# Another order of the steps of a five-layer tower on one core

**Trace summary.** How to read it: one execution, slowest core, us unless ns; L and a number is a source line. 1 busy time by engine, 2 the same in 40 slices (tenths; PEclk the granted TensorE clock), 3 DMA queues, 4 the chain that set the end, 5 groups by cost and what they waited for, 6 DMA issues and landing times.

```text
span 1453.6 us, 26077 instructions
## 1 busy us (share of the span) xinstructions
PE 1315.8 (91%) x7774; PEld 790.3 (54%) x7774; DVE 1176.7 (81%) x4673; ACT 877.6 (60%) x1734; POOL 819.0 (56%) x977
## 2 busy tenths in 40 slices
...
DMA packets 83934, 90.16 MB, mean 62 GB/s; under 512 B 41938, under 2 KB 44818, under 8 KB 83794
## 3 DMA queue, kind: packets, MB, share of 16 engines
...
q0 software_dynamic: 4096, 4.20, 1.5%
...
## 4 chain that ended last, share of the span: by engine, by line
PE 55%; DVE 20%; POOL 6%; DMA 6%; issue 5%; ACT 2%; SPq 2%; POOLq 0%; DVEq 0%; another core or an unknown queue 0%; ACTq 0%
PE p_y L987 17%; PE p_h L847 11%; PE p_h L848 8%; PE p_a L901 3%; PE p_t L835 3%; DVE z L1154 3%; DVE x L1187 3%; POOL xin L770 3%; DMA wb<-gates 2%; PE p_t L842 2%; DMA gates<-gt 2%; DVE part L1278 1%; PE p_h L886 1%; PE p_a L866 1%; DVE bn L1101 1%
## 5 line engine op out<-in xcount | busy, mean ns | idle before, releaser
L1089 ACT ACTIVATE hid<-p_h,f_b 128x512 f32<-128x512 f32 x768 | 481.8, 685 | 263.5 <-PE p_h L848 260.8
L987 PE MATMUL p_y<-hid,f_w 128*64 128x512 f32 x1536 | 413.9, 619 | 15.9 <-DVE acc L1278 9.5
L824 POOL TENSOR_TENSOR acc<-acc,part 128x512 f32<-128x512 f32 x192 | 251.1, 1309 | 248.8 <-DVE part L1278 213.8
L847 PE MATMUL p_h<-xs,f_w_hi 128*128 128x512 f32 x768 | 338.0, 440 | 5.8 <-ACT hid L1089 3.7
L848 PE MATMUL p_h<-xs,f_w_lo 128*128 128x512 f32 x768 | 304.5, 397 | 0.0
L847 PEld LDWEIGHTS p_h<-xs,f_w_hi 128*128 128x128 f32 x768 | 145.1, 189 | 169.9 <-issue 112.3
L1278 DVE SCALAR_TENSOR_TENSOR part<-p_y,f_b,wb 128x512 f32<-128x512 f32 x192 | 142.1, 740 | 64.6 <-PE p_y L987 63.3
L1154 DVE TENSOR_SCALAR z<-h_ring,st,rs 128x64 f32<-128x64 f32 (+1 forms) x512 | 167.0, 390 | 16.6 <-POOL rs L788 7.7
L848 PEld LDWEIGHTS p_h<-xs,f_w_lo 128*128 128x128 f32 x768 | 146.0, 190 | 19.1
L770 POOL DMA_INDIRECT xin<-in_L_tok_h_q,idx_all x128 | 127.1, 993 | 51.4 <-issue 33.4
L757 POOL TENSOR_TENSOR split<-z,split 128x256 fp32r<-128x256 f32 x128 | 94.6, 744 | 88.1 <-ACT split L1020 82.6
...
## 6 DMA issues: line engine op xcount, KB each, us to landing
wb<-gates SPq DMA_DIRECT2D x128, 512.0 KB, 6.5
...
gates<-gt SPq DMA_DIRECT2D x256, 4.0 KB
...
xin<-in_L_tok_h_q,idx_all POOLq DMA_INDIRECT x128
...
```

The costliest lines, as they stand in the source:

```text
L824: nc.gpsimd.tensor_tensor(acc[layer][q][:], acc[layer][q][:], part[layer][:, p % 2, :], ALU.add).then_inc(acc_ready[layer][p], 1)
L847: nc.tensor.matmul(dst, hi, moving, start=True, stop=False)
L987: last = nc.tensor.matmul(p_y[half * D:half * D + D, :], (w.f0_w2, w.f1_w2)[layer][:, 2 * p + half, c, :], hid[layer][:, s % (HID0, HID1)[ ...
L1089: last = nc.scalar.activation(hid[layer][:, s % bufs, half, :], p_h[pair][:, half, :], ACT.Gelu, bias=(w.f0_b1, w.f1_b1)[layer][:, 2 * p + ...
```

**Timings so far.**

| what | value |
|---|---|
| time, median of 3 runs (lowest to highest) | 1460.2 us (1456.56 to 1461.46) |
| the profiled execution's own time | 1455.35 us |
| its span | 1453.6 us |
| granted TensorE clock, mean | 0.984 |
| PE busy | 1315.8 us, 91% |
| DVE busy | 1176.7 us, 81% |
| ACT busy | 877.6 us, 60% |
| POOL busy | 819.0 us, 56% |
| chain that ended last, by engine | PE 55%, DVE 20%, POOL 6%, DMA 6%, issue 5%, ACT 2% |

**Computes.**

```python
h = _L0_tok_ref(x, ...)
h = h + _L0_attn_ref(_layernorm(h, axis=-1), L0_attn_E, L0_attn_Dx, L0_attn_Dy)
h = h + _L0_ffn_ref(_layernorm(h, axis=-1), ...)
h = h + _L1_attn_ref(_layernorm(h, axis=-1), ...)
h = h + _L1_ffn_ref(_layernorm(h, axis=-1), ...)
...
for e in range(E):
    h = jax.nn.gelu(xf @ W1[e] + b1[e], approximate=False)
    out = out + w_dense[:, e:e + 1] * (h @ W2[e] + b2[e])
```

**Modification.** The list is replaced as a whole; every step of every group is in it as before, in another order. `PAIR` moves U, U12, U13 and U16 to the other PSUM pair, and `RING` grows from 13 to 15. Nothing else differs. Of the list, one stretch of before (around group 9 of the second mixture) and one of after (around group 10):

```diff
...
-Y.16 C03.13 D14.8 RS6.12 TF0.13 Z2.18 GD0.14 U10.9 RS5.15 H2.13 HI2.18 D15.8 L10.9 LO2.18 YM.16 PX.10 WB0.14 T2.18
-P12.8 XC.10 U11.9 ET.18 CH.17 C12.8 D16.8 L11.9 OU.10 D17.8 O.10 U12.9 P13.8 V.16 L12.9 CI.17 C13.8 D10.9 VC.16 TF1.8
-QS.16 U13.9 BN7.10 R1.17 SS.16 H4.8 L13.9 RS7.10 D11.9 VE.16 Z5.15 ST.8 QK.11 RS4.16 R2.17 P10.9 T5.16 HI5.15 U14.9
-QQ.11 Z7.10 LO5.15 D12.9 L14.9 KK.11 U15.9 HI7.10 H1.16 LO7.10 SC.11 L15.9 LV.11 T4.15 D13.9 MX.11 XS0.15 BN5.16 U16.9
-EX.11 P11.9 T7.10 RS5.16 PR.19 X.17 D14.9 C11.9 FT.21 LT.11 U.18 XS1.10 D15.9 CO.11 L16.9 Z6.12 G1.10 P12.9 SQ1.19
-HB.12 PT.11 RU.18 LG1.10 D00.14 C12.9 PC.11 HI6.12 U02.14 P00.14 TH1.10 LO6.12 RD1.19 G0.15 GT1.10 L02.14 RS1.19 T6.12
-D01.14 XA.12 U17.9 P01.14 GD1.10 H0.19 U03.14 C01.14 L17.9 BN2.19 D02.14 L03.14 WB1.10 LG0.15 U00.15 P02.14 TH0.15
-QK.12 L00.15 BN6.13 GR.17 C02.14 Z5.16 QQ.12 RS6.13 D03.14 KK.12 HI5.16 LO5.16 PM.17 U10.10 T4.16 P03.14 RS2.19 A.17
...
+U02.15 Z5.16 OU.12 L02.15 CI.18 D01.15 U03.15 HI5.16 P01.15 R1.18 LO5.16 O.12 SS.17 C01.15 L03.15 D02.15 VE.17 H2.14
+SC.13 RS4.17 P02.15 R2.18 BN6.14 T4.16 C02.15 D03.15 XS0.16 MX.13 T5.17 RS6.14 U00.16 P03.15 EX.13 H1.17 D10.10 C03.15
+BN5.17 D11.10 Z6.14 RS5.17 TF0.15 P10.10 G0.16 HB.14 Z5.17 D12.10 HI6.14 L00.16 LO6.14 D13.10 LG0.16 HI5.17 U01.16
+LO5.17 P11.10 TH0.16 LT.13 L01.16 GT0.16 C11.10 U14.10 X.18 GD0.16 U15.10 L14.10 CO.13 GR.18 L15.10 WB0.16 H2.15
+BN7.12 BN6.15 T6.14 RS7.12 U16.10 XA.14 PM.18 T4.17 RS6.15 QK.14 L16.10 Z7.12 U.19 RS2.20 QQ.14 U17.10 XS0.17 KK.14
+RU.19 PT.13 LV.14 G0.17 PC.13 D14.10 LG0.17 L17.10 A.18 D15.10 TH0.17 HI7.12 Z2.20 HI3.18 LO7.12 S.19 U10.11 P12.10
+HI2.20 LO2.20 CH.19 T7.12 U11.11 L10.11 C12.10 D16.10 XS1.12 L11.11 T2.20 GT0.17 U12.11 ET.20 D17.10 L12.11 LO3.18
+GD0.17 CI.19 PX.13 Y.18 XC.13 Z6.15 R1.19 SC.14 WB0.17 P13.10 HI6.15 HB.15 OU.13 YM.18 C13.10 U13.11 R2.19 D00.16
+MX.14 LO6.15 L13.11 O.13 TF1.10 EX.14 U02.16 P00.16 H4.10 V.18 X.19 ST.10 D01.16 T6.15 U.20 L02.16 P01.16 LT.14 CO.14
+C01.16 D10.11 BN2.21 XA.15 VC.18 QK.15 BN7.13 RU.20 QS.18 GR.19 RS7.13 QQ.15 KK.15 U03.16 PM.19 SS.18 L03.16 U14.11
...
-PAIR = {"U": 1, "Y": 0, "U00": 1, "U01": 1, "U02": 1, "U03": 0, "U10": 1, "U11": 0, "U12": 0, "U13": 0, "U14": 1,
-        "U15": 0, "U16": 0, "U17": 1}
-RING = 13
+PAIR = {"U": 0, "Y": 0, "U00": 1, "U01": 1, "U02": 1, "U03": 0, "U10": 1, "U11": 0, "U12": 1, "U13": 1, "U14": 1,
+        "U15": 0, "U16": 1, "U17": 1}
+RING = 15
 HID0, HID1, XBUF = 2, 4, 1
 
```

More of the change, by code:

```diff
@@ L37 @@
[L37 to L86, removed]
@@ L162 @@
-BN6.17 C11.13 T1.25 FT.25 D00.18 BN7.15 RS6.17 LT.16 P00.18 U02.18 L15.13 CO.16 RS7.15 Z6.17 D01.18 L02.18 U16.13
-GA.27 Z7.15 XT.25 P01.18 S.21 L16.13 U17.13 CH.21 SQ1.23 D02.18 HI7.15 L17.13 RD1.23 U03.18 CI.21 HI6.17 T4.20 RS1.23
-U00.19 L03.18 P02.18 R1.21 D14.13 XS0.20 LO7.15 H0.23 L00.19 G0.20 LO6.17 BN2.23 PT.16 R2.21 C01.18 U10.14 PC.16
-LG0.20 T6.17 HB.17 D15.13 L10.14 C02.18 U11.14 XA.17 X.21 TH0.20 QK.17 L11.14 T7.15 PX.16 U.22 XS1.15 QQ.17 P12.13
-XC.16 KK.17 RU.22 D03.18 C12.13 GT0.20 GR.21 P03.18 GD0.20 U01.19 LV.17 C03.18 D16.13 L01.19 TF0.18 WB0.20 PM.21
@@ L172 @@
-T7.16 PR.24 P13.14 HI5.21 XS1.16 LO5.21 CI.22 U12.15 FT.26 SQ1.24 C13.14 D00.19 L12.15 RD1.24 R1.22 RS1.24 TF1.14
-P00.19 U02.19 H4.14 D01.19 H0.24 L02.19 ST.14 R2.22 QK.18 BN2.24 U03.19 QQ.18 P01.19 T4.21 KK.18 PR.25 L03.19 C01.19
-X.22 D02.19 XS0.21 FT.27 SQ1.25 U00.20 G0.21 L00.20 T1.26 P02.19 U13.15 GA.28 LV.18 XT.26 D03.19 L13.15 LG0.21 U01.20
-P03.19 TH0.21 RD1.25 G1.16 GT0.21 L01.20 D00.20 T1.27 U02.20 LG1.16 C02.19 XT.27 GD0.21 L02.20 P00.20 RS1.25 SC.18
-TH1.16 D10.15 WB0.21 GT1.16 C03.19 U.23 GA.29 TF0.19 RU.23 D11.15 H2.19 GD1.16 U14.15 H0.25 P10.15 GR.22 L14.15 MX.18
@@ L182 @@
-RS5.22 Z7.17 T6.19 D16.15 XA.19 PM.23 HI7.17 QK.19 LO7.17 Z5.22 U12.16 QQ.19 RS2.25 A.23 KK.19 L12.16 U.24 Z6.20
-HI3.23 SC.19 LV.19 RU.24 HB.20 D17.15 HI5.22 LO3.23 HI6.20 LO5.22 T7.17 Z2.25 Y.23 XS1.17 LO6.20 T4.22 OU.18 P13.15
-HI2.25 XS0.22 LO2.25 MX.19 D00.21 C13.15 YM.23 EX.19 T2.25 U02.21 P00.21 U13.16 O.18 D01.21 BN7.18 LT.19 RS7.18 P01.21
-V.23 L02.21 CO.19 G0.22 C01.21 Z7.18 L13.16 D12.16 U14.16 ET.25 VC.23 LG0.22 T6.20 HI7.18 QS.23 D13.16 L14.16 LO7.18
-SS.23 P11.16 XA.20 U03.21 TH0.22 VE.23 C11.16 GT0.22 TF1.15 L03.21 QK.20 RS4.23 D02.21 QQ.20 H4.15 U00.22 GD0.22
@@ L202 @@
-T7.20 L17.18 Y.25 XS1.20 R2.26 D16.18 VE.24 Z6.22 HI2.27 RS4.24 T5.24 YM.25 HI6.22 G1.20 LO2.27 D17.18 LO6.22 H1.24
-U12.19 HB.22 P13.18 T2.27 BN5.24 C13.18 V.25 L12.19 LG1.20 D00.23 ET.27 RS5.24 VC.25 X.26 T6.22 TH1.20 U02.23 QS.25
-XA.22 SS.25 L02.23 TF1.18 U13.19 VE.25 Z5.24 RS4.25 QK.22 P00.23 L13.19 GR.26 H4.18 QQ.22 GT1.20 ST.18 HI5.24 T5.25
-D01.23 LO5.24 U.27 P01.23 GD1.20 U03.23 H1.25 RU.27 C01.23 D02.23 BN5.25 L03.23 T4.24 WB1.20 KK.22 RS5.25 XS0.24
-P02.23 SC.22 PM.26 C02.23 U00.24 LV.22 A.26 L00.24 D03.23 Z5.25 HI3.26 U01.24 P03.23 HI5.25 LO3.26 C03.23 D10.19 MX.22
@@ L212 @@
-VE.26 RD1.29 Z6.23 RS4.26 TF1.19 R2.27 D11.20 H4.19 RS1.29 HI6.23 U14.20 ST.19 P10.20 RS7.21 H0.29 D12.20 L14.20
-BN2.29 LO6.23 T5.26 D13.20 H1.26 HB.23 U15.20 P11.20 BN5.26 T6.23 C11.20 D00.24 L15.20 Z7.21 RS5.26 U02.24 XA.23
-P00.24 HI7.21 U16.20 L02.24 LO7.21 X.27 D01.24 L16.20 QK.23 U17.20 QQ.23 P01.24 GR.27 L17.20 KK.23 C01.24 Z5.26 D02.24
-PM.27 U00.25 HI5.26 LO5.26 P02.24 T7.21 RS2.29 A.27 L00.25 LV.23 U03.24 HI3.27 U.28 XS1.21 LO3.27 L03.24 T4.26 C02.24
-Z2.29 G1.21 D14.20 XS0.26 RU.28 Y.27 LG1.21 HI2.29 LO2.29 U10.21 YM.27 TH1.21 T2.29 G0.26 L10.21 D15.20 GT1.21 ET.29
@@ L217 @@
-U11.21 P12.20 GD1.21 V.27 L11.21 LG0.26 C12.20 D03.24 VC.27 U01.25 TH0.26 P03.24 QS.27 WB1.21 GT0.26 C03.24 D16.20
-L01.25 SS.27 TF0.24 U12.21 VE.27 H2.24 GD0.26 RS4.27 D17.20 L12.21 BN6.24 T5.27 P13.20 SC.23 RS6.24 WB0.26 H1.27
-D00.25 C13.20 BN5.27 U02.25 P00.25 RS5.27 TF1.20 MX.23 L02.25 D01.25 H4.20 U03.25 EX.23 P01.25 ST.20 Z5.27 T1.31
-C01.25 D02.25 U00.26 P02.25 LT.23 PX.22 C02.25 CO.23 L03.25 D10.21 Z6.24 S.28 XC.22 XT.31 U13.21 HB.24 CH.28 L00.26
-OU.22 PT.23 L13.21 D11.21 O.22 PC.23 U14.21 CI.28 HI5.27 HI6.24 LO5.27 PR.30 L14.21 LO6.24 P10.21 R1.28 T4.27 U15.21
@@ new lines @@
+RS5.0 LO3.1 CI.2 Y.1 Z5.0 R1.2 Z2.3 HI5.0 LO5.0 T4.0 YM.1 R2.2 HI2.3 LO2.3 XS0.0 BN2.4 G0.0 U00.0 LG0.0 T2.3 V.1 L00.0
+X.2 TH0.0 ET.3 U01.0 VC.1 GT0.0 QS.1 SS.1 L01.0 GR.2 VE.1 GD0.0 RS4.1 U.3 PM.2 T5.1 D00.0 WB0.0 RU.3 H1.1 RS2.4 A.2
+BN5.1 U02.0 HI3.2 LO3.2 T1.5 L02.0 S.3 RS5.1 Z2.4 Y.2 XT.5 CH.3 GA.7 HI2.4 PR.5 T1.6 YM.2 FT.7 SQ1.5 XT.6 CI.3 P00.0
+R1.3 Z5.1 D01.0 LO2.4 U03.0 P01.0 HI5.1 R2.3 LO5.1 RD1.5 C01.0 T4.1 L03.0 D02.0 RS1.5 X.3 XS0.1 G0.1 GA.8 T2.4 U00.1
+ET.4 P02.0 U.4 L00.1 H0.5 D03.0 LG0.1 RU.4 V.2 P03.0 TH0.1 S.4 GT0.1 VC.2 C02.0 U01.1 GR.3 QS.2 L01.1 C03.0 TF0.0 PM.3
@@ new lines @@
+GD0.1 CH.4 PR.6 D00.1 FT.8 SQ1.6 WB0.1 H2.0 U02.1 CI.4 L02.1 BN6.0 R1.4 SS.2 T1.7 VE.2 RD1.6 RS6.0 XT.7 BN2.5 T5.2
+RS4.2 Z6.0 R2.4 RS1.6 H1.2 HI6.0 BN5.2 LO6.0 H0.6 RS5.2 T6.0 P00.1 PR.7 XA.0 HB.0 Z5.2 RS2.5 QK.0 FT.9 SQ1.7 HI5.2
+RD1.7 D01.1 QQ.0 KK.0 U03.1 LO5.2 P01.1 RS1.7 T4.2 LV.0 SC.0 L03.1 D02.1 C01.1 H0.7 XS0.2 MX.0 A.3 GA.9 U00.2 HI3.3
+P02.1 EX.0 Z2.5 D03.1 LO3.3 BN2.6 Y.3 P03.1 G0.2 YM.3 PT.0 C02.1 PC.0 LG0.2 V.3 L00.2 X.4 C03.1 LT.0 TH0.2 VC.3 U01.2
+HI2.5 QS.3 TF0.1 L01.2 PX.0 LO2.5 GT0.2 XC.0 GR.4 CO.0 GD0.2 H2.1 BN6.1 SS.3 T2.5 D00.2 VE.3 PM.4 RS6.1 ET.5 WB0.2
@@ new lines @@
+U02.2 RS4.3 Z6.1 T5.3 U.5 L02.2 RS2.6 H1.3 OU.0 BN5.3 HI6.1 RU.5 O.0 S.5 RS5.3 BN7.0 A.4 CH.5 HI3.4 LO6.1 HB.1 T6.1
+RS7.0 XA.1 P00.2 Z5.3 D01.2 LO3.4 HI5.3 CI.5 LO5.3 U03.2 P01.2 R1.5 Z2.6 C01.2 T4.3 L03.2 QK.1 D02.2 R2.5 XS0.3 Z7.0
+HI2.6 Y.4 QQ.1 P02.2 LO2.6 HI7.0 KK.1 C02.2 U00.3 YM.4 G0.3 LO7.0 L00.3 T2.6 D03.2 LG0.3 ET.6 LV.1 V.4 TH0.3 P03.2
+U01.3 VC.4 GT0.3 C03.2 T7.0 SC.1 L01.3 QS.4 XS1.0 TF0.2 X.5 GD0.3 U10.0 U.6 L10.0 MX.1 GR.5 WB0.3 RU.6 H2.2 EX.1 BN2.7
+U11.0 PM.5 T1.8 D00.3 GA.10 BN6.2 A.5 SS.4 U02.3 HI3.5 VE.4 L11.0 LO3.5 G1.0 LG1.0 L02.3 Y.5 P00.3 TH1.0 RS6.2 XT.8
@@ new lines @@
+A.6 RU.7 MX.2 D00.4 HI3.6 U02.4 EX.2 LO3.6 RS5.5 Z2.8 Y.6 GA.11 Z5.5 PX.1 YM.6 S.7 Z6.3 XC.1 L02.4 V.6 P00.4 CH.7
+D01.4 HI6.3 HI5.5 VC.6 LO6.3 U03.4 HI2.8 XT.9 HB.3 OU.1 L03.4 QS.6 T6.3 P01.4 U17.0 LO5.5 CI.7 XA.3 D14.0 C01.4 L17.0
+T4.5 O.1 R1.7 SS.6 LO2.8 XS0.5 D15.0 BN7.1 PT.2 VE.6 P12.0 RS7.1 QK.3 PC.2 R2.7 PR.9 QQ.3 RS4.6 Z7.1 T5.6 D02.4 FT.11
+SQ1.9 KK.3 C12.0 HI7.1 U00.5 H1.6 LO7.1 G0.5 P02.4 L00.5 T2.8 BN5.6 C02.4 D03.4 ET.8 LG0.5 U01.5 RS5.6 P03.4 TH0.5
+LT.2 T7.1 L01.5 GT0.5 C03.4 D16.0 XS1.1 D17.0 TF0.4 LV.3 GD0.5 U10.1 Z5.6 U11.1 L10.1 CO.2 X.7 WB0.5 SC.3 HI5.6 L11.1
@@ new lines @@
+LO5.6 U12.1 U.8 MX.3 L12.1 P13.0 EX.3 RD1.9 U13.1 C13.0 H2.4 D00.5 BN6.4 RS1.9 T4.6 LT.3 RS6.4 H0.9 CO.3 GR.7 XS0.6
+P00.5 L13.1 BN2.9 G0.6 RU.8 PM.7 U02.5 LG0.6 TF1.0 RS2.9 L02.5 PX.2 H4.0 D01.5 XC.2 Z6.4 ST.0 TH0.6 A.7 U03.5 GT0.6
+HI3.7 HB.4 HI6.4 PT.3 LO6.4 L03.5 G1.1 PC.3 LO3.7 GD0.6 P01.5 T6.4 OU.2 XA.4 LG1.1 Y.7 C01.5 O.2 WB0.6 TH1.1 D02.5
+GT1.1 PX.3 YM.7 GD1.1 U00.6 XC.3 P02.5 OU.3 L00.6 Z2.9 QK.4 C02.5 T1.10 WB1.1 D03.5 QQ.4 GA.12 XT.10 U01.6 O.3 HI2.9
```

(16 more changed lines are left out.)

352 lines of the change are left out of this document (195 added, 157 removed).

**Effect.** The edit cost 1.7% of the run time.

The new list is slower: 1484.4 us median (1481.42 to 1485.9, 4 runs) against 1460.2 us, a ratio of 1.0167 (95% interval 1.0143 to 1.0191). The profiled execution took 1484.17 us, its span is 1482.3 us, 28.7 us longer than before.

The account below looks back on a forecast made before the run. The prediction took TensorE to bound the steady stretch, busy 350.5 of 365 us. About 110 fewer changes there and back at 0.19 us save 21 us, of which 14 us reach the end: 1446 us, between 1420 and 1473.

Parts of the forecast that it names:

- Changes of the division: On TensorE, around D steps: 0.19 us there and back, three to four fewer per group, about 110 in all, saving 21 us.
- The sum: TensorE time saved over the whole kernel: 110 x 0.19 = 21 us, of which 14 us reach the end.
- two thirds of the saving reach the end: Steady stretch: VectorE, idle 36.6 of 365 us, can follow but not everywhere, so 14 us reach the end.
- Ramp and tail look alike: Start and end of the kernel: claimed alike in both lists; no time of their own was given.
- The strongest way to the other side: D behind P at p_y: 128 meetings, 0.3 us more each, add 38 us, about 1477 us; slower by over 0.3%: 0.26.

**Why the prediction was wrong.**

The main cause of the slowdown: the new list needs a more punctual VectorE than this kernel has. TensorE's work at equal clock did become 20.5 us shorter, but its idle time grew by 33.6 us, and the waits of D steps for VectorE to empty the shared bank p_y grew by 22.8 us (15.1 to 37.9 us), more than any other. Its work at the lower of its two clock levels, half the speed, grew too, from 71.8 to 103.3 us, which cost 15.7 us more. Idle time and clock together are well over twice what TensorE saved. Shown by runs, each with the same engine lightened in both lists by leaving out part of its work: with VectorE at full work the lists lie 24.2 us apart, with it some 100 us lighter 12.9 us, some 200 us lighter 3.2 us; with ScalarE 150 us lighter 23.5 us, though U's waits for the gelu fell from 9.7 to 3.4 us. The rest of the new list's extra idle time, some 18 us, stays when VectorE is light, U's waits for the gelu (8.1 us more than in the old list) and D's for p_y (7.5 us more) above all, and the saved TensorE work then covers it. Of the 12.0 us by which transposes wait longer for GpSimd's split, 9.3 us lie ahead of 284 us, where the new list loses nothing.

Step by step:

- *Changes of the division cost TensorE time, 0.19 us there and back, and the new list has about 110 fewer, 21 us of work.* The sum came out, 20.5 us at equal clock and 18.8 to 20.8 us in the pairs with a lightened engine, but in part by luck. The changes fell from 923 to 759, that is 82 there and back and not 110, or 16 us at that price; and the price left out what two D steps in a row save inside themselves, 0.13 us (1.87 us against twice 1.00). Nor do many D steps stand in twos: only 27 stand directly behind another D (12 before), and A, V or PX are neighbours of a D 117 times (57 before). The Trainium skill, TensorEngine Tiling (Array Packing), Key Properties, says that changing the tiling mode drains TensorE; the trace of before agrees, with 0.33 and 0.34 us between starts where 0.24 us lie without a change.
- *VectorE has 36.6 us idle per 365 us of the steady stretch, so it can follow, and two thirds of the saving reach the end.* This is the step that failed: nothing of the saving reached the end, and TensorE waited 33.6 us more. An average share of idle time says nothing of whether P, VectorE's emptying of p_y, comes when D needs it. VectorE ran its steps in the order of the list: a P of 0.72 us stood behind a scan that waited 4.45 us for a DMA, and TensorE stood for 4.35 us. The failure isn't one of load alone: in the stretch of 126 us that loses most, 15 us, the new list asked 107.3 us of VectorE beside the TensorE work that had 95.5 us beside it before, but with VectorE some 200 us lighter, and 89.8 us of its work in that stretch, it still lost 12 us.
- *The sum knew no clock.* It took TensorE's time at one speed. But a pause can be paid again in half-speed work behind it: 15.7 us more in the profiled pair, 4 to 8 us more in three other pairs of the two lists with an engine's load changed.
- *Ramp and tail look alike.* This held: both lists have done the same work at 284 us, and from 775 us on they keep nearly the same pace (525 against 523 us for equal work). The loss lies between, which reading the ends of the list couldn't show.
- *The strongest way to the other side: D steps that stand together wait for p_y, 1477 us.* Near in time by luck: it named the right bank, but for the wrong reason. In a pair of the second mixture the second D adds to the bank without waiting for VectorE. Only about 7 of the new list's 40 us of TensorE's gaps ahead of D steps lie where D stands behind another step of the same division. With 84 D pairs joined in the old list and nothing else changed, D's waits for p_y fell, from 15.1 to 12.0 us. That kernel lost 10.9 us too, with U waiting 12.1 us for the gelu (5.2 before) and the transposes of TF 9.8 us for the accumulator (2.7 before).

What stays open: which feature of the list makes it lean on VectorE. The scan ahead of P in one stretch is read from the trace, and why the other stretch loses its 15 us no run shows; no run changed only the distance that the list looks ahead, or only `PAIR` or `RING`, and none made GpSimd lighter. How much of the clock's cost belongs to VectorE's lateness stays open too: it was lowest, 3.9 us, with ScalarE lighter, where the distance stayed.
